# Second aggregation of a relational graph network: a product with counted link matrices instead of gathered rows

## The diff under test

The second aggregation no longer gathers rows. Edges are sorted into 20 groups (10 blocks of sources times two halves of 625 destinations), each padded to whole grains of 256 edges, 98 grains in all. For each grain VectorE makes one-hots of the source in its block and of the destination in its half (fp16), TensorE multiplies them into one PSUM tile that keeps running sums, and ScalarE copies the tile to a snapshot (int16) of the grain's group. The difference of two snapshots of neighbouring groups is the matrix of link counts of a block pair. Sixteen grains are counted before the node sums are loaded back, the others between the matmuls of the dense blocks. `xw` stays in SBUF; each output block is a sum of ten fp32 products of link counts with `xw` blocks. The bias `b_gcn` is added to `x` by ten indirect DMAs inside the message loop instead of by GpSimd at the end. Cut to its core:

```diff
-    G = R + NB
+    HN = N // 2
+    HW = HN + 1
+    NQ = 2 * NB
+    G = R + NQ
+    GRAIN = 2 * P
+    GRAINS = (E + NQ * GRAIN) // GRAIN
+    GAP = 16
+    PER_BLOCK = -(-(GRAINS - GAP) // (NB - 1))
-    AGG_TILES = -(-((E + NB * (P - 1)) // P) // U) * U
+    AGG_TILES = 2 * GRAINS
...
         def _(sp):
-            for b in range(NB):
-                sp.wait_ge(s_xw, b + 1)
-                for lo, hi in PARTS:
-                    sp.dma_start(xw_dram[b * ND + lo:b * ND + hi, :], acc[lo:hi, slot_of(b), :]).then_inc(s_xwst, 16)
...
         def _(pool):
+            def add_bias(b):
+                nc.gpsimd.indirect_dma_start(
+                    xt[:, b, :], None, b_gcn.rearrange("(o d) -> o d", o=1),
+                    bass.IndirectOffsetOnAxis(zero_row[:, 0:1], 0), compute_op=ALU.add).then_inc(s_xb, 16)
             for j in range(SURE_PAIRS):
                 pair(j)
+                if 4 <= j < 4 + NB:
+                    add_bias(j - 4)
...
-            for b in range(NB):
-                nc.gpsimd.tensor_tensor(xt[:, b, :], xt[:, b, :], bgcn, ALU.add).then_inc(s_xb, 1)
-            def gather_rows(w, u):
-                nc.gpsimd.indirect_dma_start(
-                    rows6[:, u, :], None, xw_dram,
-                    bass.IndirectOffsetOnAxis(idx_xw[:, w:w + 1], 0)).then_inc(s_g6[u], 16)
...
         def _(act):
+            def snapshot(j):
+                group = group_of(act, j)
+                act.wait_ge(s_counted, j + 1)
+                nc.scalar.copy(snaps[:, bass.ds(group + 1, 1), :].rearrange("p o (h n) -> p (o h) n", h=2),
+                               psT[0][0:ND, :].rearrange("p (h n) -> p h n", h=2)[:, :, 0:HW // 2]).then_inc(s_snap, 1)
+            for j in range(GAP):
+                snapshot(j)
+            gcn_hi(0)
+            for b in range(NB):
+                todo = grains_of(b)
+                for j in todo[:len(todo) // 2]:
+                    snapshot(j)
+                if b:
+                    gcn_out(b - 1)
+                if b + 1 < NB:
+                    gcn_hi(b + 1)
+                for j in todo[len(todo) // 2:]:
+                    snapshot(j)
+            gcn_out(NB - 1)
...
         def _(dve):
+            def grain(j):
+                u = j % 2
+                if j >= 2:
+                    dve.wait_ge(s_counted, j - 1)
+                for i in range(2):
+                    V.tensor_scalar(hot_src[u][:, i, :], iota_h[:, 0:P], src_at[:, 2 * j + i:2 * j + i + 1], None,
+                                    ALU.is_equal)
+                    last = V.tensor_scalar(hot_dst[u][:, i, :], iota_d[:, :], dst_at[:, 2 * j + i:2 * j + i + 1], None,
+                                           ALU.is_equal)
+                last.then_inc(s_grain, 1)
+            def node_links(b):
+                if b >= 2:
+                    dve.wait_ge(s_linked, b - 1)
+                half, at = b // (NB // 2), b % (NB // 2) * ND
+                V.tensor_tensor(links[b % 2][:, :, :], snaps[:, half * NB + 1:half * NB + NB + 1, at:at + ND],
+                                snaps[:, half * NB:half * NB + NB, at:at + ND], ALU.subtract).then_inc(s_links, 1)
+            def result(b):
+                dve.wait_ge(s_linked, b + 1)
+                V.scalar_tensor_tensor(halves(xt[:, b, :]), yview(b % 2, ND), dinv[:, b:b + 1], halves(xt[:, b, :]),
+                                       ALU.mult, ALU.add).then_inc(s_fin, 1)
...
         def _(pe):
+            def grain(j):
+                pe.wait_ge(s_grain, j + 1)
+                if j:
+                    pe.wait_ge(s_snap, j)
+                for i in range(2):
+                    for h in range(2):
+                        last = mm(psT[0][0:ND, h * BANK:h * BANK + HW // 2], hot_src[j % 2][:, i, 0:ND],
+                                  hot_dst[j % 2][:, i, h * (HW // 2):(h + 1) * (HW // 2)], start=j == 0 and i == 0,
+                                  stop=False, skip_group_check=True)
+                last.then_inc(s_counted, 1)
+            def gcn_product(b):
+                bank, places = psY[b % 2], slots(b)
...
+                        last = mm(o, lo, hi_w(c, h), start=False, stop=(c == KC - 1))
+                        if not (h == 1 and c == KC - 1):
+                            for j in places[h * KC + c]:
+                                grain(j)
...
+            for j in range(GAP):
+                grain(j)
             pe.wait_ge(s_evac, tiles_done(pe))
...
+            for b in range(NB):
+                pe.wait_ge(s_links, b + 1)
+                if b >= 2:
+                    pe.wait_ge(s_fin, b - 1)
+                elif b == 0:
+                    pe.wait_ge(s_xw, NB - 1)
+                for k in range(NB):
+                    if b == 0 and k == NB - 1:
+                        pe.wait_ge(s_xw, NB)
+                    for h in range(2):
+                        last = mm(psY[b % 2][0:ND, h * BANK:h * BANK + HALF], links[b % 2][:, k, :],
+                                  acc[:, slot_of(k), h * HALF:(h + 1) * HALF], start=k == 0, stop=k == NB - 1,
+                                  skip_group_check=True)
+                last.then_inc(s_linked, 1)
```

More of the change, by code:

```diff
@@ L55, in relational_gnn_kernel @@
     BANK = 512
-    G = R + NB
+    HN = N // 2
[6 more added lines that the diff above has]
+    PER_BLOCK = -(-(GRAINS - GAP) // (NB - 1))
+    assert HW % 2 == 0 and HN % ND == 0 and NQ <= R
     MSG_TILES = (E + R * P) // P
-    U = 6
-    AGG_TILES = -(-((E + NB * (P - 1)) // P) // U) * U
-    TW = 194
+    AGG_TILES = 2 * GRAINS
+    TW = 198
     assert MSG_TILES % 2 == 0 and max(MSG_TILES, AGG_TILES) < TW
-    assert MSG_TILES * P + ET < 1 << 15
+    assert max(MSG_TILES, AGG_TILES) * P + ET < 1 << 15
     LAYERS = R + 1
@@ L80, in relational_gnn_kernel @@
     assert 2 * SURE_PAIRS * P < E // 2 + 2 * P and 2 * SURE_PAIRS <= MSG_TILES
-    AGG_GROUPS = AGG_TILES // U
-    SURE_GROUPS = -(-E // (U * P))
-    LAYER, BLK, TOTAL, END = range(4)
+    LAYER, BLK, TOTAL = range(3)
     h_dram = nc.dram_tensor("h_rows", (N + P, D), f32, kind="Internal").ap()
@@ L126, in relational_gnn_kernel @@
         wraw = nc.alloc_sbuf_tensor_at("w_raw", [P, KC, D], f32, offset=ring_at + 16 * WN)
-        rows6 = wraw
+        ring_end = ring_at + 16 * WN
+        snaps = nc.alloc_sbuf_tensor_at("snapshots", [ND, NQ + 1, HW], i16, offset=ring_at)
+        links_at = ring_at + -(-2 * (NQ + 1) * HW // 32) * 32
+        links = [nc.alloc_sbuf_tensor_at(f"links{u}", [ND, NB, ND], f32, offset=links_at + 5024 * u) for u in range(2)]
+        assert 4 * N <= 5024 and links_at + 2 * 5024 <= ring_at + 8 * WN
+        hot_dst = [nc.alloc_sbuf_tensor_at(f"hot_dst{u}", [P, 2, HW], f16, offset=ring_end + 2528 * u) for u in range(2)]
+        hot_src = [nc.alloc_sbuf_tensor_at(f"hot_src{u}", [P, 2, P], f16, offset=ring_end + 2 * 2528 + 4 * P * u)
+                   for u in range(2)]
         xt = sb("x_nodes", [ND, NB, D], f32)
@@ L171, in relational_gnn_kernel @@
         node_row = sb("node_row", [ND, NB], i32)
-        idx_xw = sb("idx_xw", [P, TW], i32)
-        dloc = sb("dst_local", [P, TW], f32)
-        ctrl = sb("ctrl", [1, 4, TW], i32)
+        src_at = sb("src_in_block", [P, TW], f32)
+        dst_at = sb("dst_in_half", [P, TW], f32)
+        iota_d = sb("iota_d", [P, HW], f16)
+        zero_row = sb("zero_row", [ND, 1], i32)
+        ctrl = sb("ctrl", [1, 3, TW], i32)
         dinv = sb("dinv", [ND, NB], f32)
@@ L183, in relational_gnn_kernel @@
         invbuf = [sb(f"invbuf{u}", [P, 1], f32) for u in range(2)]
-        selector = [sb(f"selector{u}", [P, P], f32) for u in range(3)]
+        zeros = sb("zeros", [P, P], f32)
         psT = [ctx.enter_context(nc.psum_tensor(f"psT{u}", [P, 2 * BANK], f32)) for u in range(2)]
@@ L254, in relational_gnn_kernel @@
         s_suml = [sem(f"sums_loaded{g}") for g in range(len(LOADS))]
-        s_g6 = [sem(f"agg_gathered{u}") for u in range(U)]
-        s_sel, s_ap, s_aa = sem("agg_selector"), sem("agg_product"), sem("agg_added")
+        s_grain, s_counted, s_snap = sem("grain_onehots_ready"), sem("grain_counted"), sem("snapshot_taken")
+        s_snap0 = sem("first_snapshot_zero")
+        s_links, s_linked = sem("links_ready"), sem("links_product")
         s_passed = sem("waits_passed")
-        s_xw, s_xwst = sem("xw_ready"), sem("xw_stored")
+        s_xw = sem("xw_ready")
         s_fin, s_out = sem("out_ready"), sem("out_stored")
@@ L351, in tiles_done, with grains_of, slots, group_of @@
             return eng.value_load(ctrl[0:1, TOTAL, 0:1], min_val=2 * SURE_PAIRS, max_val=MSG_TILES)
[L353 to L370, removed]
+        def grains_of(b):
+            lo, hi = (min(GRAINS, GAP + PER_BLOCK * n) for n in (b, b + 1))
+            return range(lo, hi)
+        assert grains_of(NB - 1) == range(GRAINS, GRAINS)
+        def slots(b):
+            todo = grains_of(b)
```

(154 more changed lines are left out.)

105 lines of the change are left out of this document (36 added, 69 removed).

## The program it belongs to

```python
h = jnp.maximum(_layernorm(x, axis=-1), 0.0)
seg = edge_type * n + dst
agg = jax.ops.segment_sum(h[src], seg, num_segments=N_REL * n)
cnt = jax.ops.segment_sum(ones, seg, num_segments=N_REL * n)
mean = agg.reshape(N_REL, n, -1) / jnp.maximum(cnt, 1.0).reshape(N_REL, n, 1)
h1 = jnp.einsum('rni,rio->no', mean, W_rel) + h @ W_root + b_rgcn
xw = h1 @ W_gcn
deg = jax.ops.segment_sum(ones, dst, num_segments=n) + 1.0
dinv = jax.lax.rsqrt(deg)
norm = dinv[src] * dinv[dst]
out = jax.ops.segment_sum(xw[src] * norm[:, None], dst, num_segments=n)
out = out + xw * (dinv * dinv)[:, None] + b_gcn
x = x + out
```

## The kernel as it stood

| what | value |
|---|---|
| median of 3 runs | 1662.22 us (1657.37 to 1663.66) |
| the profiled execution's own time | 1661.28 us |
| its span | 1659.5 us |
| granted TensorE clock, mean | 0.979 |
| TensorE matmul busy | 1529.6 us (92%) |
| VectorE busy | 1087.6 us (66%) |
| ScalarE busy | 527.9 us (32%) |
| GpSimd busy | 933.1 us (56%) |
| chain that ended last | PE 62%, DMA 17%, DVE 9%, issue 5%, POOL 4% |

### Profiler output for the unedited kernel

One profiled execution on the slowest core, in us unless ns is written; L12 is line 12 of the kernel. 1 busy time (PEld: TensorE's weight loads), 2 busy tenths in 40 slices (PEclk: granted clock), 3 DMA queues, 4 the chain that ended last, 5 costly groups with the idle time before them and its releaser, 6 DMA issues.

```text
span 1659.5 us, 33650 instructions
## 1 busy us (share of the span) xinstructions
PE 1529.6 (92%) x8866; PEld 1349.7 (81%) x8867; DVE 1087.6 (66%) x2338; ACT 527.9 (32%) x635; POOL 933.1 (56%) x738
## 2 busy tenths in 40 slices
PE   0899879999999999999999999999999939799998
PEld 0577669999999999999999989999999939655554
DVE  9899846666666666666665565565565532388887
ACT  7578323433343333333333432333332302000000
POOL 0110346666666566666666676776676550377764
PEclk9999989999999999999999999999999969899999
DMA  8611368888878887888788888888888751489997
GB/s 224 167 40 35 92 195 202 206 219 229 206 202 229 223 204 200 234 217 208 201 237 212 209 210 248 207 205 249 225 207 244 164 121 55 159 304 306 320 310 260
DMA packets 103485, 339.64 MB, mean 205 GB/s; under 512 B 19576, under 2 KB 21487, under 8 KB 103450
## 3 DMA queue, kind: packets, MB, share of 16 engines
q0 software_dynamic: 63136, 229.68, 54.8%
q1 hardware_dynamic: 37495, 105.55, 19.1%
q10 hardware_dynamic: 2819, 4.01, 0.9%
HBM read 269.38 MB, written 73.63 MB: 207 GB/s over the span
## 4 chain that ended last, share of the span: by engine, by line
PE 62%; DMA 17%; DVE 9%; issue 5%; POOL 4%; ACT 1%; DVEq 1%; ACTq 0%; SPq 0%; POOLq 0%
PE psY L1162 13%; PE psY L1164 12%; PE psY L1163 12%; DMA node_sums<-y_out,sum_row 11%; PE psT L1266 8%; PE psY L1329 7%; PE psT L1329 3%; DMA w_raw<-xw_rows,idx_xw 2%; PE psY L1208 2%; PE psT L1252 2%; DVE oh_c L929 1%; POOL invbuf L468 1%; DVE oh_hi L921 1%; DMA h_gathered_too<-h_rows,idx_src 1%; POOL h_gathered L460 1%
## 5 line engine op out<-in xcount | busy, mean ns | idle before, releaser
L1162 PE MATMUL psY<-w_ring,a_hi 128*128 (+1 forms) x1752 | 611.6, 349 | 0.0
L1164 PE MATMUL psY<-w_ring,a_lo 128*128 (+1 forms) x1752 | 589.2, 336 | 0.0
L1163 PE MATMUL psY<-w_ring,a_hi 128*128 (+1 forms) x1752 | 588.7, 336 | 0.0
L473 POOL DMA_INDIRECT node_sums<-y_out,sum_row x136 | 230.0, 1691 | 237.8 <-DVE sum_row L1042 168.4
L1162 PEld LDWEIGHTS psY<-w_ring,a_hi 128*128 128x128 f32 (+1 forms) x1752 | 332.3, 190 | 0.0
L1163 PEld LDWEIGHTS psY<-w_ring,a_hi 128*128 128x128 f32 (+1 forms) x1752 | 330.8, 189 | 0.0
L1164 PEld LDWEIGHTS psY<-w_ring,a_lo 128*128 128x128 f32 (+1 forms) x1752 | 329.5, 188 | 0.0
L678 ACT ACTIVATE y_out<-psY,invbuf 128x768 f32<-128x768 f32 x136 | 122.5, 901 | 625.9 <-PE psY L1164 406.9
L1058 DVE TENSOR_TENSOR a_lo<-psT,a_hi 128x768 fp32r<-128x768 f32 x137 | 130.9, 955 | 215.6 <-ACT a_hi L662 213.8
L520 POOL DMA_INDIRECT w_raw<-xw_rows,idx_xw x162 | 153.2, 946 | 138.7 <-DMA xw_rows<-acc 76.8
L1266 PE MATMUL psT<-same_dst,h_gathered 128*128 128x128 f32 x1644 | 213.8, 280 | 15.3 <-DVE same_dst L1028 8.8
(11 more groups left out here) (228 smaller groups left out, 1400.4 us busy)
## 6 DMA issues: line engine op xcount, KB each, us to landing
w_raw<-in_L_gnn_W_rel_dram SPq DMA_DIRECT2D x34, 2304.0 KB
node_sums<-in_L_gnn_b_rgcn_dram SPq DMA_DIRECT2D x1, 3750.0 KB
x_nodes<-in_x_dram SPq DMA_DIRECT2D x5, 672.0 KB
h_rows<-h_gathered ACTq DMA_DIRECT2D x10, 336.0 KB
xw_rows<-acc SPq DMA_DIRECT2D x10, 336.0 KB
out_dram<-acc SPq DMA_DIRECT2D x10, 336.0 KB
acc<-node_sums SPq DMA_DIRECT2D x4, 672.0 KB
w_raw<-xw_rows,idx_xw POOLq DMA_INDIRECT x162, 4.5
```

Of the source, the lines that this page charges most:

```text
L473: nc.gpsimd.indirect_dma_start(sum_dram, bass.IndirectOffsetOnAxis(sum_row[u][:, 0:1], 0), ysb[u][:, :], None, compute_op=ALU.add).then_in ...
L1162: mm(o, hi, w_hi(c, h), start=(c == 0), stop=False)
L1163: mm(o, hi, w_lo(c, h), start=False, stop=False)
L1164: last = mm(o, lo, w_hi(c, h), start=False, stop=(c == KC - 1))
```

## Measured

The kernel now needs 6.4% more time.

The changed kernel takes 1768.11 us (median of 4 runs, 1767.24 to 1769.14) against 1662.79 us of the kernel before, measured beside it: ratio 1.0641, 95% interval 1.0617 to 1.0665. It is 6.4% slower. The profiled execution has a span of 1765.7 us (before 1659.5 us).

What follows compares the result with a forecast made beforehand. TensorE was taken to set the pace at the kernel's end: 227 - 130 - 75 = 22 us gained there, a microsecond or two more at the end, about 9 and 4 us lost earlier; net 10 to 14, so 1648 us, range 1622 to 1675.

Steps and rivals of the forecast that it cites:

- a gain of 22 us: End of the kernel: 227 us removed, 130 us of new products and 75 us of longer dense stage added.
- the new sum: Second aggregation: 10 x 20 fp32 matmuls of 384 columns at 0.65 us each, 130 us in all.
- What they replace: Old aggregation with its gathers and the store ahead of it, about 227 us from the end of the dense blocks.
- sixteen grains, 23 us, fit the hole in which TensorE is almost idle: Ahead of the dense blocks: sixteen of 98 grains, 23 us, were to fit where TensorE is almost idle.
- turn of count and copy: Each grain: count and snapshot alternate on one PSUM tile, about 1.45 us, with 0.57 us counting and 0.68 us copying.
- I put this stage at 145 us instead of 70: Dense stage: the other 82 grains hide only part of the dense matmuls; with ScalarE's dense work 145 us, not 70.
- The start: Sorting into twenty groups lengthens scan and neighbouring VectorE steps, about 9 us; wider table columns cost the message loop about 4 us.
- The named way to the other side: Count-snapshot turns take 1.8 us instead of 1.45, dense stage 175 us, time about 1675 us; slower was given 0.17.

## Review

### Why the prediction was wrong

The forecast was 1648 us, range 1622 to 1675, and faster. Measured were 1768 us.

**The main cause.** The second sum as link products is cheap, but making the link counts isn't, and the forecast gave it half its price: 75 us in the dense stage (the ten blocks multiplied by `W_gcn`, up to the first product of the sum) and nothing in the hole ahead of it (from the last message product to the first dense transpose). Without the 98 grains of counting (256 edges each), and all else as changed, the kernel took 1609.3 us, 3.1% less than before. So counting costs 158.8 us, about 36 in the hole and 122 in the dense stage.

The rest of the balance: from the last message product to the last product of the sum the kernel before takes 327.0 us, the one without counting 222.6 us (18.9 in the hole, 74.7 in the dense stage, 129.0 in the sum). Of these 104.4 us, 88.8 lie in the sum itself, 8.6 in TensorE's wait for the first gathered rows, and some 7 in a slow VectorE step that has nothing to do with gathering (last section). The ten bias additions moved into the message loop cost 48 us (1719.2 us without them), the longer sorting and wider tables 5 us. 158.8 - 104.4 + 48 + 5 - 1.2 is 106.2 us, the difference of the spans. Without the bias additions the changed kernel was still 3.5% slower: the counting alone outweighs the gain.

By stages, the forecast missed by 36 us in the hole (put at no change), by 40 us in the dense stage and the sum together (a gain of 22 us was forecast, they lose 18) and by 40 us up to the last message product (13 against 53 us). Its own terms add up to a gain of 10 or 11 us, of which it made 14.

**Right: the new sum.** 200 fp32 matmuls at 0.65 us were put at 130 us; they took 129.02 us without a break. What they replace was put at 227 us; in the trace of the kernel before it is 226 us from the last dense product to the last product of the sum.

**Missing from the sum: the bias additions.** The forecast gave the ten indirect DMAs in the message loop no term. They run from 301 to 496 us. In that stretch the loop's gathers took 9.6 us to land in the median (6.0 us in the kernel before, 7.7 us in the changed kernel without the additions), VectorE waited 55.8 us for them (not at all without the additions), and 50 us held about 250 matmul records of 324. Without the additions the kernel took 1719.2 us. Reading 125 different rows instead of one row 125 times left it at 1763.0 us, so the single row is not the cause. Each addition took 10.9 to 13.9 us to land and kept GpSimd, which issues the gathers too, for 3.2 us in the median; how the 48 us divide between the shared queue, the adding and GpSimd's time isn't shown. The Trainium skill, "DMA: Bandwidth & Descriptors", section "SWDGE vs HWDGE vs iDMA", says that only GpSimd's software queue can add during a transfer, and that a single such queue is allocated; by that rule these additions could not have gone past the gathers on another queue. The trace is in line with it, no more: the gathers of just that stretch are late.

**Failed: "sixteen grains, 23 us, fit the hole in which TensorE is almost idle".** An idle TensorE was read as free time of all engines, and even by its own price the 23 us were more than the 19.1 us of that hole. There VectorE, which makes the one-hots, went for 20.6 us through 27 loop turns without work, so no grain could begin; the kernel before shows the same 19.5 us as "issue" ahead of a VectorE step. With the turns taken away on all engines the kernel took 1744.0 us, 24 us less, 20 of them in the hole. And the grains are slower there than forecast: 2.24 us a turn of count and copy instead of 1.45, mostly because the granted clock stood at 1.2 GHz for all of them and four passes took 1.29 us. So the first dense transpose came 55.2 us behind the last message product instead of 19.1 us.

**Mis-sized: "I put this stage at 145 us instead of 70".** That counting on TensorE and copying on ScalarE alternate, because there is one PSUM tile for both (PSUM is the memory of TensorE's results), was right: copying half as much took 23 us off (1745.0 us). But the dense stage took 197.0 us. Two terms were off. The turn measured 1.69 us, not 1.45: four passes of 313 columns took 0.74 us where the sum had 0.57, and the hand-over between the engines 0.26 us where it left 0.20; over 82 grains that is some 20 us. The larger part is a wait that the sum didn't have: once per block VectorE stood in program order behind ScalarE's dense copy, TensorE got no one-hots for about 3 us, and the granted clock dipped. With VectorE's order changed and nothing else, the stage took 162.2 us and the kernel 1732.0 us, 36 us less. No run combined this with the shorter loop or with leaving out the bias additions.

**Too high: the start.** Sorting into twenty groups and the wider tables were put at 9 + 4 us. The scan grew as forecast, from 14.83 to 18.16 us, but in all the last message product came only 5 us later once the bias additions were out.

**The named way to the other side** (turns of 1.8 us, dense stage of 175 us, 1675 us) pointed at the right stage. It was too small, because it knew neither the stop of VectorE, nor the hole, nor the bias additions.

### What to carry to other kernels

When work with a producer, a consumer and one buffer is put into a hole, look at what every engine that takes part does in that hole, the "issue" time ahead of its next step too, and price the whole turn (both engines, both hand-overs, the clock that the row of the hole shows), not the busy time of the engine that was idle. When another engine's helper work is laced into a pipelined stage, write down the program order of each engine once: an in-order wait for a step that isn't urgent stopped the urgent one nine times here, and another order of that engine gave back 36 us. And a few transfers on the queue that feeds the main loop aren't free because the engine that issues them has idle time; here ten cost 48 us.

### What the runs showed of the hardware

- The granted clock stayed at 1.2 GHz for 35 us in which TensorE had matmuls in every turn (19.72 us of 35.00 busy). Where grains began right behind the message loop, it was 2.4 GHz at first and fell while they ran. The timeline of the run without empty turns:

```profile
1374.27 0.76 PE L1322 MATMUL psT<-hot_dst,hot_src 128*125 128x313 f16 x4 [1.73 <-DVE hot_dst L1102]
```

```profile
1377.69 1.28 PE L1322 MATMUL psT<-hot_dst,hot_src 128*125 128x313 f16 x4 [0.97 <-ACT snapshots L677]
```

  With dense matmuls between the grains and no stop (33.29 us of 42.00 busy) it stayed at 2.4 GHz. The Trainium skill, "TensorE: Matmul & The Clock Gate", section "A second HAM failure mode: psum-queue depth-cycling", describes short idle times between groups of matmuls as enough to make the clock swing between its two levels; the trace agrees that such turns lose the clock, but here it did not swing back until the dense matmuls came.

- A turn of a loop that finds no work cost VectorE about 0.76 us (an estimate, 20.6 us over 27 turns), a price that no group of instructions shows; without the turns, on all engines, the kernel was 24 us faster.

- In the kernel before, a VectorE step of ten columns took 10.08 us, where others of its shape took 0.17 us, and it ended with GpSimd's ten additions beside it (timeline):

```profile
1337.36 18.13 POOL L517 TENSOR_TENSOR x_nodes<-x_nodes,h_gathered 125x768 f32<-125x768 f32 x10
...
1345.44 10.08 DVE L1099 TENSOR_TENSOR degree<-degree_kept,dinv 125x10 f32<-125x10 f32 x1 [19.52 <-issue]
```

  The additions end at 1355.49 us, the step at 1355.52 us. TensorE waited 8.8 us there between the first two dense blocks, against 2.0 us at the same place in the changed kernel, which has neither this step nor GpSimd's additions at that place; so the change gave back some 7 us here. That the additions slow the step is likely, but no run takes them apart.
